# Eight-core transformer step: when the first attention issues four loads meant for the layer behind it

## The diff under test

The four loads are issued at step 62 of SyncE's program instead of step 55. The wait ahead of them stays the same one (the scores of step 54 are done). In SyncE's program order they so move from ahead of the spills of the key jobs of steps 55 to 59, of `turn_sums(6)` and of both `spread_sums(5)` and `spread_sums(6)` to behind all of these. Nothing else changes, and as many bytes are moved.

```diff
-LAST_LOOK = 53
+LAST_LOOK, HAND_ON = 53, 7
@@ -760,8 +760,8 @@
-                if "handed_on" in setup and s == first_step[1 + max(n for n in range(NGR) if groups[n][0] is setup["handed_on"][0])]:
-                    sp.wait_ge(s2_mm, HG * s)
+                if "handed_on" in setup and s == HAND_ON + first_step[1 + max(n for n in range(NGR) if groups[n][0] is setup["handed_on"][0])]:
+                    sp.wait_ge(s2_mm, HG * (s - HAND_ON))
                     for dst, src, done in setup["handed_on"][1]:
                         sp.dma_start(dst, src).then_inc(done, 16)
```

## The program it belongs to

```python
# block 1: y = softmax(q k^T, causal) v + softmax(qc kc^T) vc ; 16 heads of 16
x = x + xattn0(layernorm(x), ctx)
# block 2: two layers of windowed attention (8 heads of 64) and a gated FFN
x = x + ffn0(layernorm(x))          # h @ wqkv[l], rotary tables, local_attention, ...
# block 3: cross-attention, keys = ctx @ Wk + bk, values = ctx @ Wv + bv
x = x + xattn1(layernorm(x), ctx, ctx)
# block 4: mixture of experts
x = x + moe(layernorm(x))
```

## The kernel as it stood

| | us |
|---|---|
| time before, median of 3 (lowest to highest) | 872.91 (868.63 to 875.02) |
| the profiled execution's own time | 870.33 |
| its slowest core's span (core 4) | 868.5 |
| its cores' spans | 855.6 to 868.5 |

### Profiler output for the unedited kernel

How to read it: one execution, slowest core, us unless ns; L and a number is a source line. 1 busy time by engine, 2 the same in 40 slices (tenths; PEclk the granted TensorE clock), 3 DMA queues, 4 the chain that set the end, 5 groups by cost and what they waited for, 6 DMA issues and landing times. The chain is left out here.

```text
span 868.5 us, 16234 instructions; the slowest of 8 cores (855.6 to 868.5 us)
## 1 busy us (share of the span) xinstructions
PE 778.8 (90%) x4800; PEld 378.2 (44%) x4819; DVE 471.5 (54%) x797; ACT 460.0 (53%) x998; POOL 165.3 (19%) x233
## 2 busy tenths in 40 slices
PE   5989999999996988888998998978799998997998
PEld 2544323232232444456555655743222222244898
DVE  3168787877840055565465455238978885015121
ACT  4346777878784713444446245332368787841221
POOL 5240201202143113221050330120100101105100
PEclk9899999999998999999999999999989999997999
DMA  7787500101036238000000000069200634008000
GB/s 144 135 157 125 81 2 2 26 2 28 1 65 152 37 110 224 1 1 1 1 2 2 1 1 2 1 105 163 28 1 1 112 147 159 15 1 218 2 2 13
DMA packets 55024, 49.19 MB, mean 57 GB/s; under 512 B 22313, under 2 KB 46014, under 8 KB 54942
## 3 DMA queue, kind: packets, MB, share of 16 engines
q1 hardware_dynamic: 54942, 48.16, 26.3%
HBM read 40.48 MB, written 6.05 MB: 54 GB/s over the span
## 5 line engine op out<-in xcount | busy, mean ns | idle before, releaser
L906 DVE TENSOR_REDUCE first_mx<-first_ps 128x2 f32<-128x1024 f32 (+4 forms) x136 | 144.2, 1097 | 40.9 <-PE first_ps L985 23.1
L877 ACT ACTIVATE first_prob<-first_ps 128x512 f32<-128x512 f32 (+4 forms) x272 | 135.4, 565 | 32.8 <-PE first_ps L1013 22.6
L906 DVE TENSOR_REDUCE last_mx<-last_ps 128x2 f32<-128x1024 f32 (+1 forms) x104 | 117.1, 1179 | 21.7 <-PE last_ps L985 21.2
L877 ACT ACTIVATE last_prob<-last_ps 128x512 f32<-128x512 f32 (+1 forms) x208 | 111.5, 598 | 26.4 <-PE last_ps L1013 25.6
L1013 PE MATMUL first_ps<-first_cross_qpack,first_cross_kpack 112*128 112x512 bf16 (+1 forms) x208 | 64.8, 391 | 9.0 <-ACT first_prob L877 7.8
L1013 PE MATMUL last_ps<-last_late_qpack,last_late_kpack 112*128 112x512 bf16 (+1 forms) x208 | 66.9, 394 | 3.5 <-ACT last_prob L877 2.2
L1028 PE MATMUL last_ps<-last_prob,all_late_vals 128*17 128x512 f32 (+3 forms) x536 | 59.3, 515 | 0.9 <-ACT last_work L861 0.9
L1028 PE MATMUL first_ps<-first_prob,first_cross_vals 128*17 128x512 f32 (+2 forms) x424 | 55.1, 590 | 0.3
L1013 PEld LDWEIGHTS first_ps<-first_cross_qpack,first_cross_kpack 112*128 112x128 bf16 (+1 forms) x208 | 18.0, 99 | 70.9 <-issue 66.2
L1013 PEld LDWEIGHTS last_ps<-last_late_qpack,last_late_kpack 112*128 112x128 bf16 (+1 forms) x208 | 16.9, 99 | 71.5 <-issue 69.7
L1973 PE MATMUL local_ps<-local_hnT,local_w 128*128 128x256 f32 (+1 forms) x192 | 44.6, 382 | 1.7 <-DVE local_hnT L1805 1.1
(11 more groups left out here) (337 smaller groups left out, 1283.6 us busy)
## 6 DMA issues: line engine op xcount, KB each, us to landing
tail_w<-in_L_ffn_W SPq DMA_DIRECT2D x8, 1024.0 KB, 9.6
first_cross_kpack<-cross_kspill SPq DMA_DIRECT2D x24, 200.1 KB, 5.9
last_late_kpack<-late_kspill SPq DMA_DIRECT2D x24, 200.1 KB, 7.8
moe_w<-in_L_ffn_W SPq DMA_DIRECT2D x8, 512.0 KB, 8.5
local_w<-in_L_ffn_w SPq DMA_DIRECT2D x2, 1364.0 KB
late_kspill<-first_beside_parts SPq DMA_DIRECT2D x6, 300.8 KB, 8.3
first_work<-first_den_spill SPq DMA_DIRECT2D x28, 64.0 KB, 2.1
first_cross_qpack<-cross_qspill SPq DMA_DIRECT2D x24, 64.0 KB, 3.6
```

Of the source, the lines that this page charges most:

```text
L877: nc.scalar.activation(prob[0:rows, i % PROBS, q0:T], ps[0:rows, SCORE_BANK + i % S2_RING, q0:T], ACT.Exp, scale=SCALE).then_inc(exp_done, 1)
L906: nc.vector.tensor_reduce(out, src, AX_X, ALU.max).then_inc(jobs.taken["dve"], 1)
```

## Forecast, written ahead of the run

Steps 56 to 62 were taken as bound by transfers, not TensorE; 12 us lost less 1 to 3 us left gives 9 to 11 us on core 4, 7 to 10 on the slowest core: 864 us, 8 in 10 between 859.5 and 870.

## On the chip

The edit saved 0.67% of the run time.

| | before | changed |
|---|---|---|
| median of the timed runs, us | 869.82 | 864.77 |
| lowest | 867.12 | 860.91 |
| ratio to before, 95% interval | | 0.9933 (0.991 to 0.9955) |
| the profiled execution's own time | 870.33 | 872.72 |
| its cores' spans | 855.6 to 868.5 | 850.2 to 871.0 |

The changed kernel is faster by 0.67%, about 5.8 us of 870. The ratio and every mean over timed runs leave out the executions in which one die ran at a lower granted clock and took longer; the medians in the table count all, and differ by 5.1 us. Its profiled execution is not the median one: one core, core 3, took 871.0 us at a mean granted clock of 0.965, and the seven others 850.2 to 858.2. Most of this core's excess does not come from the stage of the change, as is shown further down.

What follows compares the result with a forecast made beforehand.

Steps and rivals of the forecast that it cites:

- the loads hold up the key ring: Steps 56 to 62: spills queue behind the four loads, so ScalarE waits 7.5 us for key buffers, 5.1 us of it once.
- they hold up the turned sums, and through VectorE's order the score bank: Steps 56 to 62: VectorE waits 13.2 us for sums behind the loads, holding back the score bank TensorE wants.
- 1 to 3 us of waiting would be left: Step loop after the change: spills delaying each other and SyncE's serial spill, spread and turn still cost 1 to 3 us.
- 12 us are lost before, on the core with the largest hole: Core 4, steps 56 to 63: seven steps take 31.8 us against about 19.7 us at 2.8 us each; 12 us lost.
- the moved loads add no wait: After the step loop: loads issued near 280 us, first needed about 308 us after the gain, enough for 2 MB.
- The forecast's way to a slower kernel: Attention's end or first local matmuls wait for delayed or crowding loads, some 10 us beyond the gain: 883 us; over 1% slower 0.04.

## Afterwards

### Why the prediction was right in its direction and too large in its gain

The change issues four loads, 2 MB, seven steps later, behind the spills of late keys and behind the small transfers of the softmax sums. The kernel went from 869.82 to 864.77 us, ratio 0.9933 (0.991 to 0.9955), about 5.8 us. The forecast was 864 us, with 7 to 10 us of gain.

Four names are used below. The *key ring* is the four buffers through which the late attention's keys go to DRAM; ScalarE fills one again only when its spill has landed. The *turned sums* are a group's softmax sums, rearranged by small DMAs for VectorE's reciprocal. The *bank* is the PSUM bank of the last key job, which the second value job needs. The *stretch* runs from ScalarE's copy of the last group's maxima to the last value job; in all of it these chains run beside the step loop.

**The main cause.** Before, the loads stood in SyncE's queue ahead of transfers that the step loop waits for, and held up two chains at once. ScalarE waited 5.7 us a core for buffers of the key ring, and VectorE got the turned sums 27.3 us behind the start of the stretch, 5.9 us later than in the changed kernel. The stretch took 43.9 us in the mean of eight cores and takes 38.9 now; the way from there to the local layers is 14.9 us in both. These 5.0 us are the gain, within what the timed runs can tell (about 5.8 us, interval 3.9 to 7.8). In four further variants the mean of the cores' spans moved with this stretch and the way behind it, to within 1.2 us each.

**That the loads hold up the key ring: right.** The wait went from 7.5 us to none on the slowest core of before, and from 5.7 to 0.4 us in the mean.

**That they hold up the turned sums, and through VectorE's order the score bank (the bank of the last key job): right.** With the loads moved behind one spill only, the ring wait fell to 1.9 us but the sums came no earlier than before; TensorE then idled 6.5 to 9.2 us in one piece for the bank (7.8 in the mean), and the kernel took 874.14 us against 872.21 (ratio 1.0036, 0.9998 to 1.0074). The ring's gain was worth nothing by itself. With the loads left in place and only the bank freed ahead of the reciprocal, the ring wait stayed at 5.8 us and the stretch gained 2.1 us. The two chains run beside each other, so their waits can't be added as separate gains.

**That 1 to 3 us of waiting would be left: right for core 4, wrong for the chip, where 4.4 us are left.** Without a wait the stretch takes 34.5 us. In the changed kernel core 4, the core that was read, lost 1.4 us against that, less than any other; the eight lost 4.4 us in the mean and up to 5.9. This is the term that was mis-sized. Without the loads the sums still come only 21.4 us behind the start, because they pass through a serial chain of spill, landing, spread and turn, and TensorE wants the bank earlier than that, now that the ring no longer slows it. The reciprocal, which waits for the sums, stands in VectorE's program ahead of its share of the last key job, and that share frees the bank. With the share put ahead of the reciprocal, the changed kernel's stretch took 34.5 us, and the kernel 861.53 us (ratio 0.9883, 0.9826 to 0.994), although the sums themselves came hardly earlier (20.8 us). So this order alone was enough to make the rest of the loss; whether faster transfers would also have closed it was not tried.

**That a wait costs its own length: not quite, a slower clock behind it adds to it.** The forecast had no term for this. In the changed kernel about 3.2 of the 4.4 us are ScalarE's wait for the value job that stood at the bank, 0.3 come up to the first value job, and the rest, near 1 us, goes with the clock: the six cores that waited 3.7 to 4.3 us had 0.65 to 0.94 granted in the 10 us in which the wait fell, the two that waited 1.55 and 2.10 us had 1.00. With the loads moved behind one spill only, four matmuls took 2.04 us instead of 1.03 behind 6.51 us of idle, at a granted clock of 0.50.

**That 12 us are lost before, on the core with the largest hole: right for that core, but it was not the largest, and not the chip's.** The slowest core of the profile lost 12.4 us (46.9 less 34.5). Another lost 13.0, the least 6.2, and the mean was 9.4 us. The slowest core's own stretch gained 11.0 us from the one profile to the other, as forecast for it (9 to 11), but the cores gained 5.0 in the mean. Which core ends last is not decided by this stretch: the forecast carried one core's hole over to the kernel, shaded it from 9 to 11 us to 7 to 10, and that was too little.

**The base.** The predicted 864 us started from a median of 872.91 us of three runs; 21 runs give 869.82. The forecast gain of about 9 us was too large by 3 us and the base too high by 3 us. The measured time of 864.77 us is as close to the forecast as it is because these two errors cancel, which is luck.

**That the moved loads add no wait: right.** On core 4 they were issued by 283.2 us, and the first local matmul at 306.33 us waited 0.48 us, for ScalarE. With the loads at two steps instead of seven, ahead of the last spread of the sums, the stretch was as short (38.0 us) but the way from the last value job to the local layers grew from 14.9 to 17.6 us in the mean and 22.3 at most; on the worst core TensorE waited 4.1 us for GpSimd, which waited for that spread. The forecast's way to a slower kernel, loads that crowd the last transfers of the sums, was thus a real one, and moving the loads behind that spread avoids it.

**What stays open.** The small write came late behind the loads; whether it waited for its place behind them in the queue or for the bandwidth that they took is not separated, as every variant issues the loads from SyncE. Cores that run the same stage start it at different times (242.9 to 251.8 us before, 247.9 to 254.0 us now), and the stages behind take 547.1 to 564.5 us with clocks that differ by core. No run here tells what decides these, nor why one core's local layers and late attention went at a lower clock.

### What to carry to other kernels

What a large prefetch costs depends on its place: in SyncE's program, look at what is issued right behind it and who waits for that, and put the prefetch behind the last small transfer that somebody needs soon. When two waits lie in the same stretch, follow each chain to the moment at which it would end if the other were gone; the gain is the distance to the next chain, not the sum of the waits. Look for work that sits in an engine's program behind a wait that it does not need: here three moved lines of VectorE's program took another 4.4 us out of the stretch, beside the 5.0 us of the loads' move. And read such a stretch on all cores: the core that was read gained 11.0 us, the mean of the eight 5.0.

### What the runs showed of the hardware that was not expected

An 8 KB write waited 12.6 us for its landing behind 2 MB of loads and two spills of 300 KB, and SyncE, whose program waits for this landing, stood still with it: its next issues came 10 us later than in the changed kernel. With the loads moved behind one spill only, TensorE's clock fell with a single idle of 6.5 us: 0.84 in the 5 us of the idle and 0.50 (1.2 GHz) in the 5 us behind it, before it was back at 0.98. The Trainium skill, in "TensorE: Matmul & The Clock Gate", section "Part 1: The HAM clock gate", says that the throttled state is the default and that activity releases it, and the trace agrees: 0.50 was granted behind the idle and 0.98 in the 5 us after that, with TensorE at work.
